# Two recurrent layers on one core: a bias written into PSUM by VectorE, and new orders of work

## The diff under test

1. **Last chunk's bias.** In chunk 7 DVE writes the bias into the four PSUM banks ahead of the projection (`bias_to_psum`, three copies with a semaphore `bias_in_psum`). The projection's first product in each bank no longer overwrites, but adds. The 16 tanh of chunk 7 take no bias operand. PE waits for the three copies at pieces 0, 12 and 18 of chunk 7's projection, which stand in slots 5, 11 and 15 of chunk 6. The copies stand on DVE behind the last `x1_rest`, and wait for chunk 5's tanh, the last two also for `out_rows(5, 0)` and `out_rows(5, 1)`.
2. **PE's order.** `transpose_x(1)` now stands ahead of `gates(0, 0)`; the transposes of `cond` stand behind `transpose_x(2)`, `gates(3, 0)` ahead of `transpose_x(5)`, and `candidate(2)` ahead of `gates(7, 0)`.
3. **ACT's order.** It begins with `split_w(0)`, `split_x(0)`, `split_x(1)`; `layer1_weight` stands ahead of `sigmoids(0)`; the last change of the table stands behind `move_candidate(2)`.
4. **DVE's order.** The first layer's list and the head of the recurrence's are rewritten with the same operations. In the forward part `by_suffix_first(1)` and `by_suffix(6)` now stand ahead of `chain(0, 0, 4)`, `product_first(1)` ahead of `first_layer(0, 0)`, and some of chunks 2 to 7 are in another order.

```diff
+            def bias_to_psum(bank, n):
+                c = NCH - 1
+                dve.wait_ge(bias_landed, 64)
+                dve.wait_ge(h_ready, HALVES * T * (c - 1))
+                if bank < 2:
+                    dve.wait_ge(o_rows_ready, 2 * (c - 2) + bank + 1)
+                nc.vector.tensor_copy(ps[:, 4 * (c % 2) + bank:4 * (c % 2) + bank + n, 0:T // 2 * B],
+                                      bias[:, 3, bank // 2:bank // 2 + 1].unsqueeze(1).broadcast_to([P, n, T // 2 * B]))\
+                    .then_inc(bias_in_psum, 1)
...
+                    if c == NCH - 1:
+                        nc.scalar.activation(h, z, ACT.Tanh).then_inc(h_ready, 1)
...
-                project_product(c, bank, part, pair, slice(0, T // 2), i % 6 == 0)
+                project_product(c, bank, part, pair, slice(0, T // 2), c < NCH - 1 and i % 6 == 0)
...
+                        if c + 1 == NCH - 1 and i in (0, 12, 18):
+                            pe.wait_ge(bias_in_psum, (0, 12, 18).index(i) + 1)
```

and the head of the second part:

```diff
             by_suffix_first(0)
             product_first(0)
+            by_suffix_first(1)
+            by_suffix(6)
             chain(0, 0, 4)
             plus_decay(0, 0)
-            by_suffix_first(1)
-            by_suffix(6)
+            product_first(1)
             first_layer(0, 0)
-            product_first(1)
             moved_product(1)
             chain(0, 4, 8)
+            plus_decay(0, 1)
             chain(1, 0, 4)
-            plus_decay(0, 1)
-            plus_decay(1, 0)
             first_layer(0, 1)
             chain(1, 4, 8)
+            plus_decay(1, 0)
+            plus_decay(1, 1)
             product(3)
-            plus_decay(1, 1)
             first_layer(1, 0)
             first_layer(1, 1)
```

More of the change, by code:

```diff
@@ L116, in build @@
         z_in_psum = sem("z_in_psum")
+        bias_in_psum = sem("bias_in_psum")
         h_ready = sem("h_ready")
@@ L308, in tanh @@
                     act.wait_ge(z_in_psum, HALVES * (T * c + t) + a + 1)
[L309 to L312, removed]
+                    z = ps[:, 4 * (c % 2) + 2 * a + t % 2, cols(t // 2)]
+                    h = h_t[:, c % 2, a, cols(t)]
+                    if c == NCH - 1:
+                        nc.scalar.activation(h, z, ACT.Tanh).then_inc(h_ready, 1)
+                    else:
+                        nc.scalar.activation(h, z, ACT.Tanh, bias=bias[:, 3, a:a + 1]).then_inc(h_ready, 1)
             def split_x1(c, th):
@@ L344, in move_candidate @@
                                          bias=bias[:, 2, a:a + 1]).then_inc(cand_moved, 1)
+            split_w(0)
             split_x(0)
-            split_w(0)
+            split_x(1)
             split_w(1)
             split_w(2)
-            split_x(1)
+            layer1_weight()
             sigmoids(0)
@@ L590, in _ @@
             chunk_split(2)
-            i_by_den(0)
             ratio(0)
+            suffix(0, 7)
             weight_split(2)
-            chunk_split(3)
-            denominator(1)
-            suffix(0, 7)
             suffix(0, 6)
@@ L600, in _ @@
             suffix(0, 3)
-            denominator(2)
-            chunk_split(4)
             suffix(0, 2)
@@ L605, in _ @@
             suffix(0, 0)
+            chunk_split(3)
+            denominator(1)
+            i_by_den(0)
+            denominator(2)
+            layer1_weight_rest()
+            chunk_split(4)
             by_suffix(0)
@@ L610, in _ @@
             suffix(1, 7)
+            i_by_den(1)
             suffix(1, 6)
@@ L613, in _ @@
             suffix(1, 4)
-            i_by_den(1)
             suffix(1, 3)
             suffix(1, 2)
-            layer1_weight_rest()
             suffix(1, 1)
+            suffix(1, 0)
             chunk_split(5)
-            suffix(1, 0)
+            denominator(3)
             suffix(2, 7)
+            by_suffix(1)
             suffix(2, 6)
-            by_suffix(1)
+            i_by_den(2)
             suffix(2, 5)
+            denominator(4)
             suffix(2, 4)
             suffix(2, 3)
+            product(6)
             suffix(2, 2)
+            chunk_split(6)
             suffix(2, 1)
[L629 to L632, removed]
+            ratio(3)
             suffix(2, 0)
-            ratio(3)
+            suffix(3, 7)
+            by_suffix(2)
+            suffix(3, 6)
             i_by_den(3)
-            suffix(3, 7)
-            suffix(3, 6)
-            i_by_den(4)
             suffix(3, 5)
             suffix(3, 4)
+            i_by_den(4)
             suffix(3, 3)
-            chunk_split(7)
             suffix(3, 2)
-            denominator(5)
             suffix(3, 1)
@@ L648, in _ @@
             suffix(4, 7)
-            by_suffix(2)
+            chunk_split(7)
             suffix(4, 6)
+            denominator(5)
             suffix(4, 5)
@@ L655, in _ @@
             suffix(4, 2)
+            product(5)
             suffix(4, 1)
-            product(6)
+            ratio(5)
             suffix(4, 0)
+            suffix(5, 7)
+            suffix(5, 6)
             i_by_den(5)
[L660 to L665, removed]
             suffix(5, 5)
@@ L669, in _ @@
             suffix(5, 2)
+            ratio(6)
             suffix(5, 1)
@@ L672, in _ @@
             suffix(6, 7)
+            denominator(7)
             suffix(6, 6)
@@ L675, in _ @@
             suffix(6, 4)
-            i_by_den(6)
             suffix(6, 3)
@@ L679, in _ @@
             suffix(6, 1)
+            i_by_den(6)
             ratio(7)
@@ L683, in _ @@
             suffix(7, 6)
+            i_by_den(7)
             suffix(7, 5)
             suffix(7, 4)
-            i_by_den(7)
             suffix(7, 3)
@@ L715, in _ @@
             first_layer(2, None)
+            x1_rest(2, 0)
             by_suffix(4)
-            by_suffix(3)
-            x1_rest(2, 0)
             x1_rest(2, 1)
-            moved_product(4)
             chain(3, 0, 4)
@@ L724, in _ @@
             first_layer(3, None)
+            by_suffix(3)
+            moved_product(4)
             x1_rest(3, 0)
@@ L730, in _ @@
             first_layer(4, None)
+            chain(5, 0, 4)
+            chain(5, 4, 8)
             x1_rest(4, 0)
-            chain(5, 0, 4)
+            chain(6, 0, 4)
             x1_rest(4, 1)
-            chain(5, 4, 8)
             plus_decay(5, None)
-            chain(6, 0, 4)
+            first_layer(5, None)
             chain(6, 4, 8)
-            first_layer(5, None)
             chain(7, 0, 4)
@@ L743, in _ @@
             plus_decay(6, None)
+            plus_decay(7, None)
             first_layer(6, None)
-            plus_decay(7, None)
-            first_layer(7, None)
             x1_rest(6, 0)
             x1_rest(6, 1)
+            first_layer(7, None)
             x1_rest(7, 0)
             x1_rest(7, 1)
+            bias_to_psum(2, 2)
+            bias_to_psum(0, 1)
+            bias_to_psum(1, 1)
             out_sum_first()
@@ L863, in _ @@
             transpose_w(1)
+            transpose_x(1)
             gates(0, 0)
-            transpose_x(1)
             transpose_w(2)
-            transpose_cond()
             gates(0, 1)
             transpose_x(2)
+            transpose_cond()
             gates(1, 0)
@@ L876, in _ @@
             candidate(0)
+            gates(3, 0)
             transpose_x(5)
-            gates(3, 0)
             gates(3, 1)
@@ L888, in _ @@
             gates(6, 1)
+            candidate(2)
             gates(7, 0)
             gates(7, 1)
-            candidate(2)
             candidate(3)
```

3 lines of the change are left out of this document (1 added, 2 removed).

## The computation

```
f = sigmoid(x Wf^T + bf);  i = sigmoid(x Wi^T + bi);  cand = x Wh^T + bh
r = f / (f + i + eps);     q = i / (f + i + eps)
scaling[t] = product of (r + eps) over the steps t .. 63
x1 = x + cumsum(scaling * q * cand) + cumprod(r + eps) * cond
xp = x1 Wx + b
h[t] = tanh(xp[t] + h[t-1] Wh),  h[-1] = cond
out = x1 + h
```

## Where the time went without the edit

| | |
|---|---|
| median of 3 runs | 194.7 us (194.15 to 194.71) |
| the profiled execution | 194.83 us, of which its span is 193.0 us |
| mean granted clock of PE in the span | 0.987 |
| busy share of the span | PE 94%, PEld 84%, DVE 68%, ACT 60%, POOL 13% |
| the chain that ended last, by engine | PE 53%, DVE 23%, ACT 14%, issue 5%, DMA 2% |
| PE, the recurrence's products (L932) | 504 matmuls, 69.3 us busy |
| ACT, all tanh (L309) | 128, 37.2 us busy, 314 ns each |
| DVE, backward product (L445) | 64, 18.5 us busy, 290 ns each |

### One profiled run, no edit

One profiled execution on the slowest core, in us unless ns is written; L12 is line 12 of the kernel. 1 busy time (PEld: TensorE's weight loads), 2 busy tenths in 40 slices (PEclk: granted clock), 3 DMA queues, 4 the chain that ended last, 5 costly groups with the idle time before them and its releaser, 6 DMA issues.

```text
span 193.0 us, 3133 instructions
## 1 busy us (share of the span) xinstructions
PE 180.9 (94%) x1178; PEld 161.4 (84%) x1178; DVE 131.7 (68%) x292; ACT 115.4 (60%) x235; POOL 24.4 (13%) x28
## 2 busy tenths in 40 slices
PE   6799999999999995999989999999999999999990
PEld 6678878888888884787879989999999999999880
DVE  0044569999998999999999999795999520200121
ACT  3309998996996897162223264656556565645550
POOL 1000000200100011131011210222211222221000
PEclk9999999999999998899999999999999999999998
DMA  5994340750320019299003035625374473627326
GB/s 112 246 250 115 109 109 19 171 138 3 59 51 0 0 33 184 41 190 192 15 5 54 5 49 93 128 41 131 51 153 69 77 141 56 135 38 154 59 48 169
DMA packets 12910, 17.83 MB, mean 92 GB/s; under 512 B 2080, under 2 KB 10720, under 8 KB 12896
## 3 DMA queue, kind: packets, MB, share of 16 engines
q0 software_dynamic: 4960, 7.87, 24.8%
q1 hardware_dynamic: 6848, 9.77, 19.5%
q10 hardware_dynamic: 1088, 0.00, 0.3%
HBM read 5.57 MB, written 4.19 MB: 51 GB/s over the span
## 4 chain that ended last, share of the span: by engine, by line
PE 53%; DVE 23%; ACT 14%; issue 5%; DMA 2%; SPq 0%; DVEq 0%
PE ps L932 29%; PE ps L903 9%; DVE suf L445 6%; DVE den L409 3%; PE ps L941 3%; PE ps L911 3%; ACT den L289 3%; DMA x_rows<-in_x 2%; PE ps L790 2%; ACT L278 2%; PE ps L796 2%; DVE q_s L430 2%; PE ps L792 2%; PE ps L781 2%; DVE q_s L419 2%
## 5 line engine op out<-in xcount | busy, mean ns | idle before, releaser
L932 PE MATMUL ps<-h_t,wh_f 128*128 128x128 f32 x504 | 69.3, 278 | 1.0 <-ACT h_t L309 0.7
L309 ACT ACTIVATE h_t<-ps,bias 128x64 f32<-128x64 f32 x128 | 37.2, 314 | 49.1 <-PE ps L932 43.7
L932 PEld LDWEIGHTS ps<-h_t,wh_f 128*128 128x128 f32 x504 | 62.2, 191 | 4.4 <-ACT h_t L309 3.3
L790 PE MATMUL ps<-x_hi,wt_lo 128*128 128x512 f32 x96 | 38.8, 404 | 3.1 <-DVE q_s L457 2.1
L792 PE MATMUL ps<-x_hi,wt_hi 128*128 128x512 f32 x96 | 38.2, 398 | 0.0
L796 PE MATMUL ps<-x_lo,wt_hi 128*128 128x512 f32 x96 | 30.3, 398 | 0.0
L243 POOL DMA_DIRECT2D den<-h_t x14 | 16.7, 1191 | 73.4 <-ACT h_t L309 73.4
L790 PEld LDWEIGHTS ps<-x_hi,wt_lo 128*128 128x128 f32 x96 | 18.3, 191 | 7.6 <-issue 3.9
L796 PEld LDWEIGHTS ps<-x_lo,wt_hi 128*128 128x128 f32 x96 | 18.5, 194 | 4.3 <-DVE x_lo L395 0.3
L792 PEld LDWEIGHTS ps<-x_hi,wt_hi 128*128 128x128 f32 x96 | 18.3, 191 | 3.6
L445 DVE SCALAR_TENSOR_TENSOR suf<-r_d,suf 128x128 f32<-128x128 f32 x64 | 18.5, 290 | 1.8
(11 more groups left out here) (62 smaller groups left out, 232.3 us busy)
## 6 DMA issues: line engine op xcount, KB each, us to landing
x_rows<-in_x SPq DMA_DIRECT2D x16, 256.0 KB, 4.2
x_lo<-x_hi POOLq DMA_DIRECT2D x8, 512.0 KB, 5.2
den<-h_t POOLq DMA_DIRECT2D x14, 256.0 KB, 3.8
out_x<-x_rows SPq DMA_DIRECT2D x14, 256.0 KB, 3.2
out_x<-x_rows SPq DMA_DIRECT2D x2, 192.0 KB, 2.7
h_t<-in_L_cond_W_f SPq DMA_DIRECT2D x1, 256.0 KB, 4.8
h_t<-in_L_cond_W_i SPq DMA_DIRECT2D x1, 256.0 KB, 6.1
h_t<-in_L_cond_W_h SPq DMA_DIRECT2D x1, 256.0 KB, 7.4
```

The lines of the kernel that those rows point to most:

```text
L309: nc.scalar.activation(h_t[:, c % 2, a, cols(t)], ps[:, 4 * (c % 2) + 2 * a + t % 2, cols(t // 2)], ACT.Tanh, bias=bias[:, 3, a:a + 1])\
L790: last = nc.tensor.matmul(to, w_lo[:, dk, rows], x_hi[:, c, dk], start=dk == 0, stop=False, skip_group_check=True)
L932: return nc.tensor.matmul(bank[:, :, cols(t // 2)], wh_f[:, dk, a * P:(a + 1) * P], twice, start=False, stop=dk == 1, skip_group_check=True)
```

## On the chip

Run time went down by 0.71%.

| | before | after |
|---|---|---|
| median, us | 194.67 (14 runs, 194.15 to 195.14) | 193.59 (14 runs, 191.96 to 195.44) |
| ratio, 95% interval | | 0.9929 [0.9911, 0.9947] |
| profiled execution, us (span) | 194.83 (193.0) | 192.30 (190.5) |

The change is faster, by 1.1 us in the median, and its executions fall into two groups. The profiled one, 192.3, is of the early group: 2.53 less than the profiled execution of before. So the trace shows what the change does where nothing goes wrong, and the second group, 1.7 later (193.92 against 192.20, middle values), has to be explained apart from it.

A forecast was written before the change was run, and what follows sets the result against it. DVE's list bounds the first stage to 103.64 us, then the recurrence's steps on PE and tanh. First stage 1.95 plus chunk 7 0.39 minus copies 0.10 gives 2.24: 194.83 to 192.6, as a median 192.5; range 191.6 to 194.6.

The forecast's parts named there:

- the first rival: PE's start: pause growing from 0.67 to 1.7 us drops the clock, losing 1.67; 194.2, or 193.7; chance 0.28.
- VectorE's list: DVE's new first-layer order: fewer waits and cut suffix runs bring by_suffix_first(0) to 83.56, 2.13 earlier; at most 2.6.
- The waits that go and the new one: DVE: chunk_split(3) wait falls 1.68 to 0.47, those of 0.42 and 0.45 go, denominator(2) gains 0.49.
- PE's pause at 72 to 75: PE's pause of 2.10 ending at 74.79 goes, since product(5) comes earlier.
- The start: PE runs transpose_x(1) ahead of gates(0, 0), standing to 11.1; gates(0, 1) end at 17.93, cost 0.18, at most 1.0.
- the first stage: Everything up to DVE's last x1 hand-over to PE, at 103.64 before: gain 1.95 in all.
- Chunk 7: Last chunk's tanh without bias operand: 65 ns off each, counted in six steps, 0.39 gained; 0 to 0.61.
- The copies: DVE's added bias copies and PE's waits: first copy ends at 169.60, 0.1 on the path; 0 to 0.6.
- The forward orders: DVE's reordered chunks 2 to 7: moves fit before PE needs the data, costed at nothing, 0.3 each where one fails.
- Twice over, 195.8: Rival at PE's start: half clock over two low stretches, price 3.34, slower than before; chance 0.08.
- The wait moving to the inverses: Rival in the DVE-ACT loop of denominator, Ln, Exp, ratio: late by 0.6 in three places, 194.4; chance 0.14.
- More than I count: Hidden waits and 102 ns per tanh give a larger gain, 191.6; chance 0.04.

The follow-up runs named there:

- the second time: The unaltered changed kernel run again beside three variants on one chip: median 192.38 us, ratio to before 0.9887, 1 of 5 executions late.
- the forced run: Changed kernel with transpose_x(1) also waiting for the load of cond, lengthening PE's pause at the start: 194.78 us, ratio to before 1.0004.
- the earlier first projection: Changed kernel with transpose_x(1) back behind gates(0, 0), its last filler pair moved from behind the first x1's semaphore to earlier points: 191.90 us (0.9870).
- the hand-over filled: Changed kernel plus four more unused matmuls on PE ahead of the first x1: median 192.56 us, ratio to before 0.9909, 4 of 11 executions late.

## Afterwards

### Why the prediction held, point by point

The sum was made for one execution without a fall of the clock, 192.6, and the profile of after shows one: 192.3. The median of the runs lies at 193.59, between the forecast and the first rival (194.2), because the executions are of two kinds, one near each. I had put a chance on one *or* the other. That the median lies where it does is the luck of the mixture: the second time it was 192.38.

- *VectorE's list*, 2.13 taken: 2.40 in the trace and 2.19 in the time when it alone was undone. From the first inverse to `by_suffix_first(0)` after took 83.62 - 23.56 = 60.06, where 62.50 stood before: 2.44. Most of the 0.3 too little lies between 32 and 38. I had a suffix step with something else behind it at 0.21; but where that is `by_suffix`, which needs the step's result, three steps took 35.14 - 34.10 = 1.04 before, and not 0.88. The rest is a `denominator` that took 1.22 to the next start there, and 1.14 after. VectorE before:

```profile
34.10 0.94 DVE L445 SCALAR_TENSOR_TENSOR suf<-r_d,suf 128x128 f32<-128x128 f32 x3
35.14 1.23 DVE L430 TENSOR_TENSOR q_s<-q_s,suf 128x1024 f32<-128x1024 f32 x1
```

- *The waits that go and the new one*: 0.34 ahead of `chunk_split(3)` (0.47 forecast), 0.43 ahead of `denominator(2)` (0.49), none at 61.60 and 74.26 (61.3 and 74 forecast), `by_suffix_first(0)` at 83.62 (83.7), the last x1 ended at 101.58 (101.7).
- *PE's pause at 72 to 75* is gone, and with it the low clock behind it. Length, busy time of each engine, clock:

```profile
72.00:76.00 4.00, 4.00 (x20) 3.30 (x19) 3.80 (x8) 1.99 (x3) 0.86 (x1) 1.00 0.09 16
```

  I had that low stretch of before at no cost. It may have had a small one: over 53 executions of before on three chips, the 28 with a mean clock of 0.990 or less have a median of 194.77, the 25 with 0.993 or more 194.51. The sum has no term for it.

- *The start* is the term that was mis-sized: 0.18 taken, 0.37 measured. `transpose_x(1)` began at 11.09 as forecast (11.1). But the transposes and 24 gate matmuls took to 18.13 and not to 17.93: twelve gate matmuls run from 11.94 to 14.78, 0.237 each, where I had 0.225. And the 0.37 is the difference of one pair of profiles, in which the one of before had the latest first gates of its three; by the means of the groups the start lost some 0.6. So the first stage came out at 2.06, near the 1.95 forecast, partly by luck: the list gave 2.44 and the start took 0.37 in this pair, where with 0.6 the stage would have come to 1.8.
- *Chunk 7*, 0.39 taken: 0.46. The mechanism was right. Of the seven distances between the steps' first tanh five fell by 0.09 to 0.10, and the two with four transposes beside them by nothing and 0.01 (1.55 from 180.87 to 182.42, and as much before). I had the gain per step too small, since the copy of 249 ns was the wrong neighbour, and one step too many. The Trainium skill (ScalarE: Activation LUTs, What ACT_TABLE_LOAD costs) has about 93 ns for each pointer operand; the trace has 90, so the trace agrees, and by the page the term would have been 0.56 over the six steps, and 0.47 over five.
- *The copies*, 0.1 on the path: slot 5 waits as forecast, by some hundredths. VectorE's copy, and the projection behind it:

```profile
166.85 0.69 DVE L560 COPY ps<-bias 128x512 f32<-128x512 f32 x1
```

```profile
167.69 0.35 PE L920 MATMUL ps<-x_hi,wx_lo 128*128 128x256 f32 x1
```

  The projection starts 0.22 after its step's tanh, 0.17 before. The copy had the price of the row taken for it, 0.69.
- *The forward orders*, costed at nothing beyond the pause: nothing, by the run that put them back.
- *The rivals.* The clock can fall at the start, as the forced run shows, and by the argument above it did so in the late group: its price was forecast at 1.67, and measured at 1.6 in the forced run and 1.7 between the groups. Twice over, 195.8: no profile shows it, but the execution at 195.44 had a mean clock of 0.977, the lowest of the fourteen, and may be one. What I had for it, slow first matmuls of PE, no row shows as the clock: the granted clock reads 1.00 there. The wait moving to the inverses: no, VectorE's timeline marks no idle time from 32.14 to 83.62. More than I count: 0.29 more by the profile.

For the clock I had weighed the Trainium skill (TensorE: Matmul & The Clock Gate, Part 1), by whose table the clock falls after PE has been idle, against the row of 2.10. The forced run sides with the row: PE worked at 8.46 and again from 11.85, and the clock fell at about 12.3, in the middle of work. My reading that by the page a broken pause does nothing does not hold here, and it was too narrow: the same part also tells of a kernel in which short idles between groups of matmuls made the clock fall and rise.

### What to carry to other kernels

Before a reordering is credited with a wait that it removes, look for the next place where the same consumer waits for the same producer: the forward order and the earlier first projection both gave up what they had won at the next wait, five and eleven microseconds later. Orders on two engines are one change: the list that was worth 2.2 cost 1.3 without PE's. And where an edit makes an engine wait for a load at the start, price the clock as well as the wait; if the gain behind it is not seen in the rows, leave the old order.

### What the runs showed that I had not expected

One kernel ran late in 8 of 13 executions the first time and in 1 of 5 the second. A median over such a mixture depends on how many fall on either side, and says less than the two groups and their distance. The mean granted clock names nearly all of the late ones (0.991 or less in 12 of 13), but not surely: one of them, with the hand-over filled, had 0.999. And a low mean does not have to be dear: a stretch behind the last matmul costs nothing that the times show, and before differed by only some 0.26 us between its low and its high means.
